# Two 64-row products at a time on the two halves of TensorE's array, in the experts stage of a mixture-of-experts kernel

## The chip, the cores and the metric

The kernel runs on one core of one Trainium2 chip. The time is device microseconds of one execution. The core has TensorE (in a profile PE for its products and PEld for its weight loads), VectorE (DVE), ScalarE (ACT), GpSimd (POOL) and SyncE (SP, which here only starts transfers). TensorE holds a stationary operand, which a weight load brings into its array of 128 by 128 cells, and streams the columns of a moving operand through it; the results add up in PSUM, eight banks of 512 floats in each of 128 partitions. ScalarE and VectorE read PSUM; GpSimd starts the indexed transfers.

## The reference, cut to what matters

Windows of audio become tokens of 192 numbers, one attention layer follows, and then a mixture of experts, which is the part that is changed:

```python
logits = jnp.einsum('gsd,de->gse', xg, w_router)
gate, idx = jax.lax.top_k(softmax(logits), 2)          # 2 of 8 experts for each token
...                                                     # dispatch: at most C slots of each expert in each group
expert_in = jnp.einsum('gsec,gsd->egcd', dispatch, xg)
h = jax.nn.relu(jnp.einsum('egcd,edf->egcf', expert_in, wi))    # wi: 8 experts, 192 x 768
expert_out = jnp.einsum('egcf,efd->egcd', h, wo)                # wo: 8 experts, 768 x 192
out = jnp.einsum('gsec,egcd->gsd', combine, expert_out)
```

64 sequences of 255 tokens are 16,320 tokens, and each goes to two experts.

## The kernel before, in words

A first stage (`attention`) makes tokens, attention, layer norm and routing, writes the normalized tokens to memory (each row once more with its last 64 numbers, so that it is 256 long) and loads all experts' weights into SBUF. The second stage (`experts`) goes through 93 blocks of slots: 83 blocks of 384 slots (three parts of 128) and then 10 of 256 (two parts), each block with one expert. For a block b:

1. SP loads the slots' table, and GpSimd gathers the token rows (`xrow`, three blocks ahead).
2. TensorE transposes them into `ps_xT` (line 1466): per part one 128x128 transpose for the first 128 numbers of a token and one for the last 64, which stand there twice. ScalarE takes the high part of the result (in the narrower format fp32r), and VectorE what is left of it, the low part: `xmain_hi`, `xmain_lo`, `xrest_hi`, `xrest_lo`. The weights are split in the same way (`wmain_hi`, `wmain_lo`; `wrest` holds the high part of the last 64 rows in partitions 0 to 63 and the low part in 64 to 127).
3. The hidden layer: six tiles (FT) of 128 of the 768 hidden numbers, each the sum of five products of 128 rows (line 1482): hi x hi, hi x lo and lo x hi of the first 128 rows, and two products with `wrest`. The tiles take turns in three PSUM banks (`ps_hid`). Behind each tile ScalarE makes relu's high part (`hid_hi`, line 1407) and then VectorE the low part (`hid_lo`, line 1445), and sets `hidden_lo_ready`.
4. The transposes of block b + 1.
5. The output: for each part j and each tile f one product of 384 columns (`hid_hi` is stationary, the high and the low part of `wo` stand side by side, line 1493) and one of 192 columns (`hid_lo` with the high part of `wo`, line 1495), into bank j of `ps_y`. ScalarE and VectorE scale the result by the gate into `yrow` (lines 1415 and 1453), and GpSimd adds it to the output by an indexed transfer (line 1376).

Every engine's list is written out in the order in which it runs. Semaphores join them: `y_ready` says that a block's output has left PSUM, `hidden_lo_ready` counts tiles that have left PSUM, `wo_lo_ready` and `xT_lo_ready` say that operands are split. What follows are the functions that the change touches.

## Time and profile before

| | |
|---|---|
| median of three runs | 1522.12 us (1520.97 to 1522.92) |
| the profiled execution | 1520.79 us, of which its span 1518.7 us |
| PE, PEld busy | 1430.2 and 1384.7 us, 9210 of each |
| DVE, ACT, POOL busy | 1094.5, 958.1, 1117.4 us |
| hidden products, line 1482 | 558 of each of five kinds, mean 329 to 336 ns |
| output products, lines 1493 and 1495 | 1614 of each, mean 363 and 250 ns |

How to read it: the duration of a product runs from its start to its modelled end and is longer than the distance from one product to the next, because they are pipelined. What a product costs TensorE is that distance, start to start. "PEclk" is TensorE's granted clock as a share of 2.4 GHz; 0.5 is its lower level, 1.2 GHz. The attention stage takes the first 505 us or so, the blocks nearly all of the rest.

### The profile page before, as it was taken

How to read it: one execution, taken by the hardware profiler on the slowest of the kernel's cores; microseconds unless marked ns; L12 is line 12 of the kernel's file. 1: busy time of each engine (PE TensorE's matmuls, PEld its weight loads, DVE VectorE, ACT ScalarE, POOL GpSimd, SP SyncE). 2: the span in 40 equal slices, each digit the busy share in tenths (PEclk: the TensorE clock that was granted, in tenths of full speed). 3: DMA queues.
4: the chain of work that ended last, by engine and by line, in shares of the span. 5: the costliest groups of instructions: out<-in, count | busy, mean ns of one | idle time of the engine just before them, and what ended most of it. 6: DMA issues, size and time to landing. Idle time of an engine off the chain costs nothing.

```text
span 1518.7 us, 30788 instructions
## 1 busy us (share of the span) xinstructions
PE 1430.2 (94%) x9210; PEld 1384.7 (91%) x9210; DVE 1094.5 (72%) x3132; ACT 958.1 (63%) x2136; POOL 1117.4 (74%) x899
## 2 busy tenths in 40 slices
PE   5899999899993499999999999999999999999997
PEld 4799898799982399999999999999999999999997
DVE  3589999888987467666666767676666667676775
ACT  1578888778883256565666666665656566666674
POOL 2127777677777478888888878788878887887784
PEclk8899999999996699999999999999999999999999
DMA  2346776445533245454544445454544444454453
GB/s 42 119 136 128 142 155 133 92 81 97 93 83 68 88 87 105 98 103 97 100 101 95 105 97 106 95 104 97 105 97 102 97 97 104 95 107 96 94 116 57
DMA packets 170917, 152.39 MB, mean 100 GB/s; under 512 B 56434, under 2 KB 147569, under 8 KB 170754
## 3 DMA queue, kind: packets, MB, share of 16 engines
q0 software_dynamic: 58816, 61.98, 25.1%
q1 hardware_dynamic: 111682, 88.44, 22.9%
q8 instruction: 75, 1.23, 0.4%
q14 instruction: 88, 0.72, 0.3%
q10 hardware_dynamic: 256, 0.02, 0.0%
HBM read 55.98 MB, written 57.80 MB: 75 GB/s over the span
## 4 chain that ended last, share of the span: by engine, by line
PE 65%; DVE 0%; issue 0%; DMA 0%; POOL 0%; SPq 0%; ACT 0%; DVEq 0%; ACTq 0%; POOLq 0%
PE ps_hid L1482 31%; PE ps_y L1493 21%; PE ps_y L1495 9%; PE ps_xT L1466 4%; POOL out L1376 0%; DMA xrow<-normalized_tokens,tab 0%; DMA tab<-slot_table 0%; DVE wout L1435 0%; DVE yrow L1453 0%; SPq L1342 0%; ACT wmain_hi L1391 0%; DVE xrest_lo L1423 0%; DVE wmain_lo L1429 0%; SPq L1339 0%; DVE xmain_lo L1422 0%
## 5 line engine op out<-in xcount | busy, mean ns | idle before, releaser
L1376 POOL DMA_INDIRECT out<-yrow,tab x269 | 427.8, 1590 | 122.1 <-issue 95.1
L1493 PE MATMUL ps_y<-wout,hid_hi 128*128 128x384 f32 x1614 | 472.1, 363 | 0.0
L1363 POOL DMA_INDIRECT xrow<-normalized_tokens,tab x269 | 373.9, 1390 | 94.6 <-issue 81.5
L1445 DVE SCALAR_TENSOR_TENSOR hid_lo<-ps_hid,hid_hi 128x384 fp32r<-128x384 f32 (+1 forms) x558 | 302.7, 543 | 186.2 <-ACT hid_hi L1407 186.1
L1495 PE MATMUL ps_y<-wout,hid_lo 128*128 128x192 f32 x1614 | 404.2, 250 | 0.0
L1407 ACT ACTIVATE hid_hi<-ps_hid 128x384 fp32r<-128x384 f32 (+1 forms) x558 | 268.2, 481 | 213.6 <-PE ps_hid L1482 213.6
L1495 PEld LDWEIGHTS ps_y<-wout,hid_lo 128*128 128x128 f32 x1614 | 308.4, 191 | 0.0
L1493 PEld LDWEIGHTS ps_y<-wout,hid_hi 128*128 128x128 f32 x1614 | 303.2, 188 | 0.0
L1058 POOL DMA_INDIRECT slot_table<-entry,idx x224 | 225.0, 1004 | 68.6 <-issue 65.7
L1415 ACT ACTIVATE yrow<-ps_y,tab 128x192 f32<-128x192 f32 x269 | 113.5, 422 | 149.2 <-PE ps_y L1495 147.8
L1482 PE MATMUL ps_hid<-xmain_hi,wmain_hi 128*128 128x384 f32 (+1 forms) x558 | 187.2, 336 | 2.4 <-DVE xrest_lo L1423 2.1
L1482 PE MATMUL ps_hid<-xmain_lo,wmain_hi 128*128 128x384 f32 (+1 forms) x558 | 184.1, 330 | 0.0
L1482 PE MATMUL ps_hid<-xmain_hi,wmain_lo 128*128 128x384 f32 (+1 forms) x558 | 184.1, 330 | 0.0
L1482 PE MATMUL ps_hid<-xrest_lo,wrest 128*128 128x384 f32 (+1 forms) x558 | 184.0, 330 | 0.0
L1482 PE MATMUL ps_hid<-xrest_hi,wrest 128*128 128x384 f32 (+1 forms) x558 | 183.8, 329 | 0.0
L1453 DVE SCALAR_TENSOR_TENSOR yrow<-ps_y,tab,yrow 128x192 f32<-128x192 f32 x269 | 103.2, 412 | 64.7 <-ACT yrow L1415 64.7
L362 POOL TENSOR_TENSOR rr<-vare,half 128x4 f32<-128x4 f32 x68 | 70.7, 1039 | 104.9 <-DVE vare L587 103.4
L1429 DVE TENSOR_TENSOR wmain_lo<-wi_main_all,wmain_hi 128x768 fp32r<-128x768 f32 x93 | 89.2, 959 | 55.6 <-ACT wmain_hi L1391 55.6
L1435 DVE TENSOR_TENSOR wout<-wo_all,wout 128x1152 fp32r<-128x1152 f32 x93 | 126.4, 1359 | 0.7 <-issue 0.6
L1482 PEld LDWEIGHTS ps_hid<-xmain_hi,wmain_hi 128*128 128x128 f32 x558 | 105.3, 189 | 4.3 <-issue 2.5
L1396 ACT ACTIVATE wout<-wo_all 128x1152 fp32r x93 | 108.6, 1168 | 0.0
L1482 PEld LDWEIGHTS ps_hid<-xmain_lo,wmain_hi 128*128 128x128 f32 x558 | 105.6, 189 | 0.0
(303 smaller groups left out, 2673.1 us busy)
## 6 DMA issues: line engine op xcount, KB each, us to landing
wrest<-wi_rest_all SPq DMA_DIRECT2D x93, 384.0 KB
out<-h SPq DMA_DIRECT2D x64, 192.0 KB, 4.6
normalized_tokens<-xn SPq DMA_DIRECT2D x64, 192.0 KB
p<-in_x SPq DMA_DIRECT2D x127, 64.0 KB
wo_all<-in_L_ffn_wo SPq DMA_DIRECT2D x8, 576.0 KB
xrow<-normalized_tokens,tab POOLq DMA_INDIRECT x269, 3.2
out<-yrow,tab POOLq DMA_INDIRECT x269
normalized_tokens<-xn SPq DMA_DIRECT2D x64, 64.0 KB
```

What stands on the lines that cost most here:

```text
L1058: pool.indirect_dma_start(self.tab_dram, bass.IndirectOffsetOnAxis(ap=self.idx[:, g % 2, i:i + 1], axis=0), self.entry[:, g % 2, i // TPG, ...
L1363: pool.indirect_dma_start(xrow[:, b % 3, j, :], None, xs_dram, bass.IndirectOffsetOnAxis(ap=tab[:, b % NTAB, j, 0:1].bitcast(I32), axis=0) ...
L1376: pool.indirect_dma_start(out, bass.IndirectOffsetOnAxis(ap=tab[:, b % NTAB, j, 0:1].bitcast(I32), axis=0), yrow[:, b % 2, j, :], None, bo ...
L1396: act.activation(wout[:, b % 2, :, 0, :], w.wo[:, bass.ds(at, FT * D)].rearrange("p (f d) -> p f d", f=FT), ACT.Copy).then_inc(wo_hi, 1)
L1407: act.activation(hid[0][:, f, 0:slots], ps_h[:, f % 3, 0:slots], ACT.Relu).then_inc(h_hi, 1)
L1415: act.activation(yrow[:, b % 2, j, :], ps_y[:, j, 0:D], ACT.Copy, scale=tab[:, b % NTAB, j, 1:2]).then_inc(y_half, 1)
L1435: dve.tensor_tensor(wout[:, b % 2, :, 1, :], w.wo[:, bass.ds(at, FT * D)].rearrange("p (f d) -> p f d", f=FT), wout[:, b % 2, :, 0, :].bit ...
L1445: dve.scalar_tensor_tensor(hid[1][:, f, slots], ps_h[:, f % 3, slots], 0.0, hid[0][:, f, slots].bitcast(F32), ALU.max, ALU.subtract).then_ ...
L1453: ins = dve.scalar_tensor_tensor(yrow[:, b % 2, j, :], ps_y[:, j, D:2 * D], tab[:, b % NTAB, j, 1:2], yrow[:, b % 2, j, :], ALU.mult, ALU.add)
L1482: ins = pe.matmul(ps_h[:, f % 3, slots], ww, xx[:, slots], start=(n == 0), stop=(n == len(terms) - 1))
L1493: pe.matmul(ps_y[:, j, 0:2 * D], slots_f[0], wout[:, b % 2, f, :, :].rearrange("p h d -> p (h d)"), start=(f == 0), stop=False)
L1495: ins = pe.matmul(ps_y[:, j, D:2 * D], slots_f[1], wout[:, b % 2, f, 0, :], start=False, stop=(f == FT - 1))
```

## The change

All of TensorE's work in the experts stage is made of products whose stationary operand has 64 rows: one reads partitions 0 to 63 and sits in the lower half of the array, one reads partitions 64 to 127 and sits in the upper half. They are issued in pairs, and the two of a pair write different PSUM banks.

- Hidden layer (`inner`): a tile's three products of the first 128 rows become three on one half and three on the other, and the last 64 rows are three products on one half alone (hi x hi, hi x lo, lo x hi), the upper half for odd tiles and the lower for even ones. Two tiles are worked on together: one pair is tile 1 on the upper half with tile 0 on the lower; later they change places.
- For this `wrest` is laid out anew: odd tiles' columns in partitions 64 to 127, even tiles' in 0 to 63, high part and low part side by side. Its making in the attention stage has half the columns (`high_rest`, `low_rest`).
- Transposes: 12 of 64 rows and 64 columns for a block of three parts, in place of 6 of 128.
- Output (`output_turns`): for each part and tile a product of the lower half and one of the upper half, in an order in which the two of a pair are never in the same part j.
- PSUM is one tensor of eight banks: transposes in 0 and 1, hidden tiles 0 to 5 in banks 0, 1, 2, 3, 7, 4, output parts in 5, 6, 7. New waits keep TensorE from starting in a bank that is still used: `hidden_first_halves_made` and `y_first_halves_made` are TensorE's own, before it goes on with a tile or part on the other half; the transposes wait for tiles 0 and 1 to have left, tile 4 for the output of the block before, and the fourth pair of the output for tile 4.

```diff
     def high_rest(self, act, e):
         act.wait_ge(self.rest_in, 32 * (e + 1))
-        act.activation(self.rest[:, e * F:(e + 1) * F], self.raw[:], ACT.Copy).then_inc(self.rest_hi, 1)
+        act.activation(self.rest[:, e * F:e * F + F // 2], self.raw[:], ACT.Copy).then_inc(self.rest_hi, 1)
...
-    ps_x = psum("ps_xT", [128, 2, 512])
-    ps_h = psum("ps_hid", [128, 3, 512])
-    ps_y = psum("ps_y", [128, J, 512])
+    banks = psum("ps_banks", [128, 8, 512])
+    ps_x, ps_y = banks[:, 0:2, :], banks[:, 5:8, :]
...
+    LOWER, UPPER = slice(0, 64), slice(64, 128)
+    TILE_BANK = (0, 1, 2, 3, 7, 4)
...
+            if b:
+                pe.wait_ge(h_lo, FT * (b - 1) + 2)
             for j in range(parts(b)):
                 for part in range(2):
-                    ins = pe.transpose(ps_x[:, part, j * 128:(j + 1) * 128],
-                                       xrow[:, b % 3, j, part * 128:(part + 1) * 128], ident[:])
+                    at = part * 64 * J + j * 64
+                    for half, rows in ((1, UPPER), (0, LOWER)):
+                        ins = pe.transpose(ps_x[:, half, at:at + 64], xrow[rows, b % 3, j, part * 128:(part + 1) * 128],
+                                           ident[rows, rows])
...
+        def main_terms(b, f, rows):
+            cols = slice(f * 128, (f + 1) * 128)
+            return [(wmain[a][rows, b % 2, cols], xmain[c][rows, 0:128 * parts(b)]) for a, c in PASSES]
+
+        def rest_terms(b, f, rows):
+            return [(wrest[rows, b % 2, a, f // 2, :], xrest[c][rows, 0:128 * parts(b)]) for a, c in PASSES]
+
+        def inner(b, both, terms, start=False, turned=False, stop=False):
+            upper, lower = both
+            pairs = zip(terms(b, upper, UPPER), terms(b, lower, LOWER))
+            for n, products in enumerate(pairs):
+                for tile, (ww, xx) in zip(both, products):
+                    ins = pe.matmul(banks[:, TILE_BANK[tile], 0:128 * parts(b)], ww, xx,
+                                    start=(start and n == 0), stop=(stop and n == 2))
...
+            if parts(b) == 3:
+                lower = [(1, 0, 3), (2, 0, 6), (0, 0, 6), (1, 3, 6)]
+            else:
+                lower = [(1, 0, 6), (0, 0, 6)]
+            upper = [(j, 0, FT) for j in range(parts(b))]
...
-            for f in range(FT):
-                wait(pe, h_lo, FT * b + f - 2)
...
-                    ins = pe.matmul(ps_h[:, f % 3, slots], ww, xx[:, slots], start=(n == 0), stop=(n == len(terms) - 1))
-                ins.then_inc(h_mm, 1)
+            inner(b, (1, 0), main_terms, start=True)
+            inner(b, (1, 0), rest_terms, turned=True)
+            inner(b, (3, 2), main_terms, start=True)
+            pe.wait_ge(h_turned, 6 * b + 2)
+            inner(b, (0, 1), main_terms, stop=True)
+            inner(b, (3, 2), rest_terms, turned=True)
+            wait(pe, y_ready, b)
+            inner(b, (5, 4), main_terms, start=True)
+            pe.wait_ge(h_turned, 6 * b + 4)
+            inner(b, (2, 3), main_terms, stop=True)
+            inner(b, (5, 4), rest_terms, turned=True)
             if b + 1 < NB:
                 transpose_x(b + 1)
+            pe.wait_ge(h_turned, 6 * b + 6)
+            inner(b, (4, 5), main_terms, stop=True)
             pe.wait_ge(wo_lo, b + 1)
-            wait(pe, y_ready, b)
...
+            for n in range(len(lower)):
+                if n < FT:
+                    pe.wait_ge(h_lo, FT * b + n + 1)
+                if n == 3 and parts(b) == 3:
+                    pe.wait_ge(h_lo, FT * b + 5)
+                if parts(b) == 3 and n in (6, 9, 12, 15):
+                    pe.wait_ge(y_turned, turned + n // 3 - 1)
...
+                for which, rows in ((0, LOWER), (1, UPPER)):
+                    j, f = (lower, upper)[which][n]
+                    pe.matmul(ps_y[:, j, 0:2 * D], hid[0][rows, f, j * 128:(j + 1) * 128],
+                              wout[rows, b % 2, f, :, :].rearrange("p h d -> p (h d)"),
+                              start=first_product(b, n, which, lower, upper), stop=False)
+                for which, rows in ((0, LOWER), (1, UPPER)):
+                    j, f = (lower, upper)[which][n]
...
+                    ins = pe.matmul(ps_y[:, j, D:2 * D], hid[1][rows, f, j * 128:(j + 1) * 128], wout[rows, b % 2, f, 0, :],
+                                    start=False, stop=done)
```

How the rows of TensorE's list change, first at the start of the hidden layer of a block of 384 slots. A row is the line, the instruction, the tile written and those read, and the output's partitions by columns; x2 are two such in a row. Before:

```order
L1482 MATMUL ps_hid<-xmain_hi,wmain_hi 128x384 [waits xT_lo_ready,hidden_lo_ready,wi_rest_in_1,wi_lo_ready]
L1482 MATMUL ps_hid<-xmain_lo,wmain_hi 128x384
L1482 MATMUL ps_hid<-xmain_hi,wmain_lo 128x384
L1482 MATMUL ps_hid<-xrest_hi,wrest 128x384
L1482 MATMUL ps_hid<-xrest_lo,wrest 128x384
L1482 MATMUL ps_hid<-xmain_hi,wmain_hi 128x384 [waits hidden_lo_ready]
```

And now (`ps_banks` is the one PSUM tensor; the two of an x2 row are the two halves of the array):

```order
L1500 MATMUL ps_banks<-xmain_hi,wmain_hi 128x384 [waits xT_lo_ready,wi_rest_in_0,wi_lo_ready]
L1500 MATMUL ps_banks<-xmain_hi,wmain_hi 128x384
L1500 MATMUL ps_banks<-xmain_lo,wmain_hi 128x384 x2
L1500 MATMUL ps_banks<-xmain_hi,wmain_lo 128x384 x2
L1500 MATMUL ps_banks<-xrest_hi,wrest 128x384 x2
L1500 MATMUL ps_banks<-xrest_lo,wrest 128x384 x2
L1500 MATMUL ps_banks<-xrest_hi,wrest 128x384 x2
L1500 MATMUL ps_banks<-xmain_hi,wmain_hi 128x384 x2
L1500 MATMUL ps_banks<-xmain_lo,wmain_hi 128x384 x2
L1500 MATMUL ps_banks<-xmain_hi,wmain_lo 128x384 x2
L1500 MATMUL ps_banks<-xmain_hi,wmain_hi 128x384 [waits hidden_first_halves_made]
```

Five products a tile have become nine pairs for two tiles, and a tile is complete only when it has been on both halves.

At the end of the hidden layer the transposes of the next block stood between the last tile and the output. Before:

```order
L1482 MATMUL ps_hid<-xrest_lo,wrest 128x384
L1466 MATMUL ps_xT<-ident,xrow 128x128 [waits xT_lo_ready,xrow_in_2]
L1466 MATMUL ps_xT<-ident,xrow 128x128 x5
L1493 MATMUL ps_y<-wout,hid_hi 128x384 [waits hidden_lo_ready,y_ready,wo_lo_ready]
L1495 MATMUL ps_y<-wout,hid_lo 128x192
```

And now, up to the second pair of the output:

```order
L1484 MATMUL ps_banks<-ident,xrow 128x64 [waits hidden_lo_ready,xT_lo_ready,xrow_in_0]
L1484 MATMUL ps_banks<-ident,xrow 128x64 x11
L1500 MATMUL ps_banks<-xmain_hi,wmain_hi 128x384 [waits hidden_first_halves_made]
L1500 MATMUL ps_banks<-xmain_hi,wmain_hi 128x384
L1500 MATMUL ps_banks<-xmain_lo,wmain_hi 128x384 x2
L1500 MATMUL ps_banks<-xmain_hi,wmain_lo 128x384 x2
L1560 MATMUL ps_banks<-wout,hid_hi 128x384 [waits hidden_lo_ready,wo_lo_ready]
L1560 MATMUL ps_banks<-wout,hid_hi 128x384
L1566 MATMUL ps_banks<-wout,hid_lo 128x192 x2
L1560 MATMUL ps_banks<-wout,hid_hi 128x384 [waits hidden_lo_ready]
```

The transposes stand before the last three pairs of tiles 4 and 5, the output follows these pairs directly, and `y_ready` is waited for earlier, before the first pair of tiles 4 and 5.

## Rows read from the trace of the kernel before

**Rows 1.** The page: engines' busy time, and the slices with the granted clock

```profile
PE 1430.2 (94%) x9210; PEld 1384.7 (91%) x9210; DVE 1094.5 (72%) x3132; ACT 958.1 (63%) x2136; POOL 1117.4 (74%) x899
...
PEclk8899999999996699999999999999999999999999
```

**Rows 2.** The page: shares of the chain that ended last

```profile
PE ps_hid L1482 31%; PE ps_y L1493 21%; PE ps_y L1495 9%; PE ps_xT L1466 4%; POOL out L1376 0%; DMA xrow<-normalized_tokens,tab 0%; DMA tab<-slot_table 0%; DVE wout L1435 0%; DVE yrow L1453 0%; SPq L1342 0%; ACT wmain_hi L1391 0%; DVE xrest_lo L1423 0%; DVE wmain_lo L1429 0%; SPq L1339 0%; DVE xmain_lo L1422 0%
```

**Rows 3.** The same chain in time: start us, us, what, instructions; one block

```profile
1004.59 5.23 PE ps_hid L1482 x30
1009.81 0.66 PE ps_xT L1466 x6
1015.57 5.23 PE ps_hid L1482 x30
```

**Rows 4.** Busy time by stretch (us, instructions, clock, DMA share, GB/s): one block; attention

```profile
1004.59:1015.57 10.98, 10.98 (x73) 10.95 (x73) 7.59 (x13) 6.77 (x13) 9.01 (x6) 1.00 0.49 100
...
100.00:460.00 360.00, 351.68 (x2167) 320.06 (x2167) 320.13 (x1570) 286.91 (x788) 268.82 (x267) 0.99 0.58 114
```

**Rows 5.** Timeline (start us, us, engine, instruction): products and loads, hidden layer

```profile
1005.49 0.33 PE L1482 MATMUL ps_hid<-xmain_lo,wmain_hi 128*128 128x384 f32 x1
1005.66 0.33 PE L1482 MATMUL ps_hid<-xmain_hi,wmain_lo 128*128 128x384 f32 x1
...
1005.67 0.19 PEld L1482 LDWEIGHTS ps_hid<-xrest_hi,wrest 128*128 128x128 f32 x1
```

**Rows 6.** Timeline: products and loads of the output

```profile
1003.28 0.36 PE L1493 MATMUL ps_y<-wout,hid_hi 128*128 128x384 f32 x1
1003.31 0.19 PEld L1495 LDWEIGHTS ps_y<-wout,hid_lo 128*128 128x128 f32 x1
1003.48 0.25 PE L1495 MATMUL ps_y<-wout,hid_lo 128*128 128x192 f32 x1
1003.49 0.19 PEld L1493 LDWEIGHTS ps_y<-wout,hid_hi 128*128 128x128 f32 x1
1003.57 0.36 PE L1493 MATMUL ps_y<-wout,hid_hi 128*128 128x384 f32 x1
```

**Rows 7.** Instructions of the set-up (ns min/median/max): loads of 96 rows

```profile
L678 PEld LDWEIGHTS ps_t<-wrc,gT x4: 188/190/192, 19.1 to 19.4; 96*128 96x128 f32 x4
L678 PEld LDWEIGHTS ps_o<-wo_x,vm_rep x4: 106/110/110, 26.9 to 27.2; 96*32 96x32 f32 x4
```

**Rows 8.** Timeline, the last hidden tile of a block on its way out of PSUM

```profile
1009.48 0.34 PE L1482 MATMUL ps_hid<-xrest_lo,wrest 128*128 128x384 f32 x1
...
1009.85 0.49 ACT L1407 ACTIVATE hid_hi<-ps_hid 128x384 fp32r<-128x384 f32 x1 [0.38 <-PE ps_hid L1482]
...
1010.38 0.56 DVE L1445 SCALAR_TENSOR_TENSOR hid_lo<-ps_hid,hid_hi 128x384 fp32r<-128x384 f32 x1 [0.31 <-ACT hid_hi L1407]
```

**Rows 9.** Timeline, two VectorE instructions in a row that read PSUM

```profile
529.12 0.55 DVE L1422 TENSOR_TENSOR xmain_lo<-ps_xT,xmain_hi 128x384 fp32r<-128x384 f32 x1
...
529.59 0.55 DVE L1423 TENSOR_TENSOR xrest_lo<-ps_xT,xrest_hi 128x384 fp32r<-128x384 f32 x1
```

**Rows 10.** Timeline, the last step of a block's output out of PSUM

```profile
1005.08 0.42 DVE L1453 SCALAR_TENSOR_TENSOR yrow<-ps_y,tab,yrow 128x192 f32<-128x192 f32 x1 [0.77 <-ACT yrow L1415]
```

**Rows 11.** Timeline of POOL, gathers of a block, and those behind a late start

```profile
1011.99 1.40 POOL L1363 DMA_INDIRECT xrow<-normalized_tokens,tab  x1 [0.30 <-issue]
1013.69 1.87 POOL L1363 DMA_INDIRECT xrow<-normalized_tokens,tab  x1 [0.31 <-issue]
...
1023.81 1.09 POOL L1363 DMA_INDIRECT xrow<-normalized_tokens,tab  x1 [0.31 <-issue]
1025.21 1.33 POOL L1363 DMA_INDIRECT xrow<-normalized_tokens,tab  x1 [0.31 <-issue]
```

**Rows 12.** The chain in time, starts of two blocks of 256 slots

```profile
1486.92 3.82 PE ps_hid L1482 x30
...
1494.64 3.81 PE ps_hid L1482 x30
```

More of the change, by code:

```diff
@@ L1332, in experts, with by_half, transposed @@
     block = ctx.enter_context(nc.Block())
+    LOWER, UPPER = slice(0, 64), slice(64, 128)
+    TILE_BANK = (0, 1, 2, 3, 7, 4)
+    def by_half(x, b):
+        return x[:, 0:128 * parts(b)].rearrange("p (j h c) -> p h j c", h=2, c=64)
+    def transposed(part, b):
+        at = part * 64 * J
+        return ps_x[:, :, at:at + 64 * parts(b)].rearrange("p h (j c) -> p h j c", c=64)
     @block.sync
@@ L1384, in high_x @@
             act.wait_ge(x_tr, b + 1)
-            act.activation(xmain[0][:, 0:128 * parts(b)], ps_x[:, 0, 0:128 * parts(b)], ACT.Copy)
-            act.activation(xrest[0][:, 0:128 * parts(b)], ps_x[:, 1, 0:128 * parts(b)], ACT.Copy).then_inc(x_hi, 1)
+            act.activation(by_half(xmain[0], b), transposed(0, b), ACT.Copy)
+            act.activation(by_half(xrest[0], b), transposed(1, b), ACT.Copy).then_inc(x_hi, 1)
         def high_wi(b):
@@ L1406, in _ @@
                 act.wait_ge(h_mm, FT * b + f + 1)
-                act.activation(hid[0][:, f, 0:slots], ps_h[:, f % 3, 0:slots], ACT.Relu).then_inc(h_hi, 1)
+                act.activation(hid[0][:, f, 0:slots], banks[:, TILE_BANK[f], 0:slots], ACT.Relu).then_inc(h_hi, 1)
             if b + 1 < NB:
@@ L1444, in _ @@
                 dve.wait_ge(h_hi, FT * b + f + 1)
-                dve.scalar_tensor_tensor(hid[1][:, f, slots], ps_h[:, f % 3, slots], 0.0, hid[0][:, f, slots].bitcast(F32),
+                dve.scalar_tensor_tensor(hid[1][:, f, slots], banks[:, TILE_BANK[f], slots], 0.0, hid[0][:, f, slots].bitcast(F32),
                                          ALU.max, ALU.subtract).then_inc(h_lo, 1)
@@ L1468, in transpose_x @@
             ins.then_inc(x_tr, 1)
+        def main_terms(b, f, rows):
[10 more added lines that the diff above has]
+                                    start=(start and n == 0), stop=(stop and n == 2))
+                    if turned and n == 2:
+                        ins.then_inc(h_turned, 1)
+                    if stop and n == 2:
+                        ins.then_inc(h_mm, 1)
@@ new lines, in output_turns, with first_product @@
+        def output_turns(b):
+            if parts(b) == 3:
[3 more added lines that the diff above has]
+            upper = [(j, 0, FT) for j in range(parts(b))]
+            return [[(j, f) for j, first, end in runs for f in range(first, end)] for runs in (lower, upper)]
+        def first_product(b, n, which, lower, upper):
+            j = (lower, upper)[which][n][0]
+            return all(run[i][0] != j for run in (lower, upper) for i in range(n))
@@ L1470, in _, with last_product, turns_before @@
+        def last_product(b, n, which, lower, upper):
+            j = (lower, upper)[which][n][0]
+            return all(run[i][0] != j for run in (lower, upper) for i in range(n + 1, len(lower)))
+        def turns_before(b):
+            return sum({3: 4, 2: 2}[parts(i)] for i in range(b))
         transpose_x(0)
         for b in range(NB):
-            slots = slice(0, 128 * parts(b))
             pe.wait_ge(wi_lo, b + 1)
@@ L1484, in _ @@
             if b + 1 < NB:
                 transpose_x(b + 1)
+            pe.wait_ge(h_turned, 6 * b + 6)
+            inner(b, (4, 5), main_terms, stop=True)
             pe.wait_ge(wo_lo, b + 1)
-            wait(pe, y_ready, b)
-            for j in range(parts(b)):
-                for f in range(FT):
-                    if j == 0:
-                        pe.wait_ge(h_lo, FT * b + f + 1)
-                    slots_f = [part[:, f, j * 128:(j + 1) * 128] for part in hid]
-                    pe.matmul(ps_y[:, j, 0:2 * D], slots_f[0], wout[:, b % 2, f, :, :].rearrange("p h d -> p (h d)"),
-                              start=(f == 0), stop=False)
-                    ins = pe.matmul(ps_y[:, j, D:2 * D], slots_f[1], wout[:, b % 2, f, 0, :],
-                                    start=False, stop=(f == FT - 1))
-                ins.then_inc(y_mm, 1)
+            lower, upper = output_turns(b)
@@ new lines, in _ @@
+            turned = turns_before(b)
+            for n in range(len(lower)):
[5 more added lines that the diff above has]
+                    pe.wait_ge(y_turned, turned + n // 3 - 1)
+                if parts(b) == 2 and n == 6:
+                    pe.wait_ge(y_turned, turned + 2)
+                for which, rows in ((0, LOWER), (1, UPPER)):
[5 more added lines that the diff above has]
+                    j, f = (lower, upper)[which][n]
+                    done = last_product(b, n, which, lower, upper)
+                    ins = pe.matmul(ps_y[:, j, D:2 * D], hid[1][rows, f, j * 128:(j + 1) * 128], wout[rows, b % 2, f, 0, :],
+                                    start=False, stop=done)
+                    if done:
+                        ins.then_inc(y_mm, 1)
+                    elif parts(b) == 3 and (n, which) in ((2, 0), (5, 1), (8, 0), (11, 1)) or parts(b) == 2 and n == 5:
+                        ins.then_inc(y_turned, 1)
```

25 lines of the change are left out of this document (12 added, 13 removed).

## The prediction

> **What bounds the kernel now.** I read the page first, then the chain of waits in order of time, then the busy time of one block, and last the timeline of single products. The page has PE busy for 94% of the span [rows 1], and of the chain that ended last the lines 1482, 1493, 1495 and 1466 are 65%, every other line next to nothing [rows 2]. In time, one block of 384 slots takes 15.57 - 4.59 = 10.98 us: 5.23 of hidden products, 0.66 of transposes, about 5.1 of output [rows 3]. In that block PE is busy for all of its 10.98 us at the full granted clock (1.00, which is 2.4 GHz); DVE has 7.59, ACT 6.77, POOL 9.01 [rows 4]. So TensorE's stream is the bound, and what counts is the distance from one product to the next. In the hidden layer it is 0.173 us (5.23/30; the rows show 0.17) [rows 3, 5]. In the output a product of 384 columns and one of 192 take 0.285 us together (0.20 + 0.09), not 0.173 x 1.5 = 0.26 [rows 6]. The reason is the weight load: the load of the next 384-column product starts only when the 192-column product does (1003.49 against 1003.48). A load of 32 columns lasts 110 ns and one of 128 columns 190, so 96 columns cost 80 ns and 128 columns occupy the load path for 0.107 us [rows 7]; six transposes in 0.66 us are 0.11 each, the same limit [rows 3]. A short product does not cover its load, a 384-column product does.
>
> **The change, part by part, for a block of 384 slots.** A pair is two products on the two halves. I first take a pair to cost what one full product cost.
>
> 1. Hidden layer. Before 6 x 5 = 30 products; now 9 groups of 3 pairs = 27 pairs. 30 - 27 = 3 products at 0.173: -0.52 us.
> 2. Output. 18 slots (3 parts x 6 tiles) of 384 + 192 columns before, 18 slots of pairs now: 0 if each half loads and streams for itself.
> 3. Transposes. 6 before, 6 pairs now with 64 columns each; the load still has 128 columns, so 0.11 a pair: 0. Bounds: -0.3 if load and stream shrink with the height, +0.65 if all 12 loads queue.
> 4. The new wait in the output. Its fourth pair (n = 3) writes the bank of hidden tile 4, so tile 4 must have left PSUM. Before, the last tile's last product started at 1009.48, ScalarE at 1009.85, VectorE at 1010.38 for 0.56: out at 1010.94, 1.46 us behind the start of that product [rows 8], and transposes and five output slots covered it. Now the transposes stand ahead of the last pairs and three output slots cover it. Count from T, the start of the last hidden pair: first output pair T + 0.17, load of the second slot T + 0.35 (under the 192-column pair), of the fourth T + 0.35 + 2 x 0.285 = T + 0.92. Tile 4 is out at T + 1.46, with 0.04 for the signal T + 1.50. TensorE stands still for 0.58 us. Tile 5, complete at the same time, follows 0.47 later, as VectorE's instructions do when one follows the other [rows 9]: T + 1.46 + 0.47 = 1.93, and the sixth slot wants it at T + 1.50 + 0.57 = 2.07. So the wait is paid once: +0.58. Behind it stand 15 slots of the output and the whole next block; nothing else of TensorE's list can pass. Bounds: +0.45 (no signal time, an output that starts late by itself) to +0.75.
> 5. The other new waits. TensorE's own signals (first halves made) come a product's 0.33 us after the last start [rows 5] and are asked for after 3 pairs, 0.52 us, or after transposes: 0. The transposes at pair 24 want tiles 0 and 1 out: they are complete with pair 12, last start 11 x 0.173 = 1.91, out at 1.91 + 1.46 + 0.47 = 3.84, wanted by a load at 23 x 0.173 = 3.98: 0, with 0.14 to spare. `y_ready` stands before pair 16, wanted at 14 x 0.173 = 2.4; before, the block's last VectorE step ended at 1005.08 + 0.42 = 1005.50, 1.1 us into the next block [rows 10], and now two parts end with the last slot, so some 0.4 later: 1.5, 0 with 0.9 to spare.
> 6. ScalarE and VectorE do the same columns per block, in other banks: 0, under PE (7.59 of 10.98). In the attention stage `high_rest` and `low_rest` have half the columns, eight times each, where PE is busy for 351.68 of 360 us [rows 4]: 0.
> 7. GpSimd. Its six transfers are busy 9.01 us a block [rows 4] with 0.3 between them, 10.8 of 10.98: it is the next bound, just hidden. The gathers of 1.40 and 1.87 us were 1.09 and 1.33 when they came later against VectorE [rows 11], so it can do about 10.0. No cost while the block stays near 11 us.
>
> Sum for a block: -0.52 + 0.58 = +0.06 us. Times 83 blocks: +5 us. The 10 blocks of 256 slots last 94.64 - 86.92 = 7.72 us; their 30 products take 3.82, 0.12 each with one wait of 0.2 in it [rows 12]. There 3 products less are -0.36, that old wait is gone, and the last tile is waited for by some 0.3: -0.2 each, -2 us. The last output leaves 0.4 later. In all +4 us on the profiled execution's 1520.8, which is 1.3 below the median of the runs: 1526 us.
>
> **Whether a pair costs one product.** No row of before has two products of 64 rows, so this is bounded. From below: rows 7 show a load of 96 rows by 128 columns at 190 ns, the same as 128 rows have in the output (0.19) [rows 6], so height doesn't shorten a load; if it did by half after all, the output slot would fall to 0.173 + 0.09 = 0.26. From above: all 54 and 72 products one behind the other. Between the two I take full overlap, the value next to the rows of whole products, since each half has its own partitions to read and its own bank to write; the other values are the rivals.
>
> A load overlaps a running product on the same rows in rows 5 (load of 1005.67, product of 1005.66). The Trainium skill, "TensorE: Matmul & The Clock Gate", Packing small matmuls, says that loads overlap running products only when the row group differs; the trace disagrees for whole loads. The Trainium skill, "TensorEngine Tiling (Array Packing)", Key Properties, says that different tiles of the array can load and multiply in parallel; no run here shows it yet. By it the sum is the 1526 above, and without it the third rival.
>
> **Rivals.**
>
> A, faster: height does shorten loads. Half loads of 0.054 us hide under the 192-column pair: output slots 18 x -0.025 = -0.45, transposes -0.3, the wait longer by 0.08: -0.6 a block on my +0.06, so 1526 - 56 = 1470; if the halves only part-way loosen each other, 1495. For it: a clear bound by loads in the output. Against it: rows 7.
>
> B, slower: the loads of one list go out strictly in order. A load of the lower half then stands behind the upper half's product that is itself still waiting. In the hidden layer 0.173 us has room for two steps; in the output one turn is load, product of 384, the other half's load 0.03 to 0.09 later, and again: a slot of 0.285 + 0.03 to 0.09. That is 18 x 0.084 = 1.5 a block less 0.25 (the wait is partly used up), +1.27, with the small blocks +8: about +115 us, 1640; at the low end +0.4 a block, 1560. It decides from the first slot in which the upper product starts 0.03 behind the lower. Middle 1600. For it: in rows 5 and 6 no load ever starts before the product ahead of it has. Against it: there only one spare place for weights exists, which would show the same.
>
> C, slower: one load path for both halves. Two loads of 0.107 in each hidden pair: 27 x 0.216 = 5.83; 12 transposes 1.30; 18 slots of four loads 7.8. 14.9 in place of 10.98: +3.9 x 83 = 326, small blocks +42: 1890. For it: rows 6 and 7 show the path as the output's limit already. Against it: the two halves' weights come from different partitions.
>
> D: no overlap at all, the change doing not what it says: 54 x 0.173 + 36 x 0.285 + 1.3 = 20.9 a block, 2400.
>
> **Chances.** My case 0.47, with its own range 1505 to 1550 (the wait's bounds, -0.13 and +0.17 a block, are -11 and +14 us; a few ns for each of 63 pairs would be +20). A 0.13, B 0.20, C 0.12, D 0.03, anything else 0.05. This kernel's measurement can tell some 0.2%, 3 us, from no change. My case gives 0.14 faster, 0.08 same, 0.25 slower, since unseen costs of pairs can only add; with the rivals and the rest halved between both signs faster is 0.14 + 0.13 + 0.03 = 0.30, same 0.08, slower 0.62. The range 1480 to 1690 holds my case, half of A, nearly all of B and half of the rest: 0.76 to 0.8.
>
> **What the changed profile would show.** Right: TensorE's stream has pairs whose starts are within 0.03 us, every 0.17 us in the hidden layer; 27 pairs end after 4.7 us; the block has one hole of about 0.6 us before the fourth output slot, released by VectorE's `hid_lo`, and lasts 11.0 us; the granted clock stays 1.00. Wrong: starts of loads spaced 0.107 throughout (C), output slots over 0.30 (B) or below 0.27 (A), no hole (then step 4 is wrong and the time is 1480), another wait named above 0.1 us a block (step 5), or POOL never idle and its queue late (step 7).

## The result, and the profile after

| | before | after |
|---|---|---|
| median of the runs shown, us | 1522.92 (1520.97 to 1524.95) | 1514.57 (1513.05 to 1515.83) |
| profiled execution, us | 1520.79 | 1515.55 |
| its span, us | 1518.7 | 1513.6 |
| one block of 384 slots, us | 10.98 | 10.94 |

The ratio is 0.9946, 95% interval 0.9931 to 0.9961: faster by 0.5%, 8.3 us between the medians and 5.2 between the two profiled executions. 1526 was forecast, 4 us slower; the sign is wrong.

The page after, answering to [rows 1] and [rows 2]: engines' busy time, the slices' granted clock, the chain that ended last.

```profile
PE 1389.6 (92%) x15208; PEld 1328.9 (88%) x15208; DVE 1073.1 (71%) x3132; ACT 915.7 (60%) x2136; POOL 1095.2 (72%) x899
...
PEclk9899999999996599999999999999999999999999
...
PE 57%; DVE 4%; ACT 3%; issue 1%; DMA 1%; POOL 0%; SPq 0%; DVEq 0%; POOLq 0%; ACTq 0%
```

The clock is as before. PE has 40 us less of busy time, but the span is only 5 shorter: DVE and ACT now own 7% of the chain. Where they come in is seen in the chain in order of time, one block, answering to [rows 3] (start us, us, what):

```profile
1001.96 4.21 PE ps_banks L1500 x48
1006.18 0.31 PE ps_banks L1484 x10
1006.49 0.68 PE ps_banks L1500 x6
1007.18 0.49 ACT hid_hi L1422
1007.66 0.02 issue
1007.69 0.57 DVE hid_lo L1459
1008.26 0.14 issue
1008.39 0.45 PE ps_banks L1560 x2
...
1012.91 4.19 PE ps_banks L1500 x48
```

The block lasts 12.91 - 1.96 = 10.95 us (10.94 in the median of 80). 48 products in 24 pairs take 4.2, as 24 whole ones did (24 x 0.173 = 4.16). From the first transpose the chain is 0.31 + 0.68 to the end of the last hidden pair; then it leaves TensorE for ScalarE's and VectorE's copies of the fifth hidden tile and comes back 1.2 us later. The same place in the timeline, answering to [rows 6] and [rows 8] (x2 merges the two halves):

```profile
1006.74 0.39 PE L1500 MATMUL ps_banks<-xmain_hi,wmain_lo 64*128 64x384 f32 x2
...
1007.16 0.87 ACT L1422 ACTIVATE hid_hi<-ps_banks 128x384 fp32r<-128x384 f32 x2 [0.60 <-PE ps_banks L1500]
1007.17 0.41 PE L1560 MATMUL ps_banks<-wout,hid_hi 64*128 64x384 f32 x2
...
1007.46 0.41 PE L1560 MATMUL ps_banks<-wout,hid_hi 64*128 64x384 f32 x2
...
1007.69 1.02 DVE L1459 SCALAR_TENSOR_TENSOR hid_lo<-ps_banks,hid_hi 128x384 fp32r<-128x384 f32 x2 [0.45 <-ACT hid_hi L1422]
...
1008.36 0.21 PEld L1560 LDWEIGHTS ps_banks<-wout,hid_hi 64*128 64x128 f32 x2 [0.63 <-DVE hid_lo L1459]
1008.39 0.45 PE L1560 MATMUL ps_banks<-wout,hid_hi 64*128 64x384 f32 x2 [0.43 <-DVE hid_lo L1459]
```

T, the last hidden pair, starts at 1006.74. The second and third output slots start 0.285 us apart, as before. The fourth would start at 1007.74 and starts at 1008.39: a hole of 0.65 us, where 0.58 was forecast. Busy time in the whole block (columns as in [rows 4]) has it too: PE 10.51 of 10.94.

```profile
1000.80:1011.74 10.94, 10.51 (x141) 10.31 (x140) 7.40 (x14) 6.32 (x13) 8.77 (x7) 1.00 0.48 101
```

The waits on PE between 700 and 1430 us name no other:

```profile
PE ps_banks L1560 <- DVE hid_lo L1459: 28.8, 67, 0.4
```

Block by block: 3 products fewer, -0.52; the transposes and the way back from them, -0.20 (from the first transpose to the next product 0.572 us before and 0.344 after, -0.23, of which the products behind them give 0.03 back); the hole with its weight load, +0.68. Sum -0.04, x 83 = -3.3. The small blocks take 7.54 us for 7.72: -1.7. That is the 5.1 us of the spans.

### The profile page after: what moved, and what is told of

It reads as the page before. It is cut to its first block, busy times and chain, and to the rows that moved or that the text cites. A ratio compares the mean times of both kernels' runs of the same rounds, so it can differ in the third digit from the quotient of the medians.

```text
span 1513.6 us, 42775 instructions
## 1 busy us (share of the span) xinstructions
PE 1389.6 (92%) x15208; PEld 1328.9 (88%) x15208; DVE 1073.1 (71%) x3132; ACT 915.7 (60%) x2136; POOL 1095.2 (72%) x899
## 4 chain that ended last, share of the span: by engine, by line
PE 57%; DVE 4%; ACT 3%; issue 1%; DMA 1%; POOL 0%; SPq 0%; DVEq 0%; POOLq 0%; ACTq 0%
PE ps_banks L1500 29%; PE ps_banks L1560 19%; PE ps_banks L1566 8%; DVE hid_lo L1459 3%; ACT hid_hi L1422 3%; PE ps_banks L1484 2%; POOL out L1391 0%; DMA out<-yrow,tab 0%; DMA xrow<-normalized_tokens,tab 0%; DVE wout L1449 0%; DVE yrow L1467 0%; ACT wmain_hi L1406 0%; DMA tab<-slot_table 0%; DVE wmain_lo L1443 0%; DVE xrest_lo L1437 0%
## 5 line engine op out<-in xcount | busy, mean ns | idle before, releaser
L1560 PE MATMUL ps_banks<-wout,hid_hi 64*128 64x384 f32 x3228 | 483.8, 359 | 36.5 <-DVE hid_lo L1459 35.6
L1566 PE MATMUL ps_banks<-wout,hid_lo 64*128 64x192 f32 x3228 | 451.1, 247 | 0.0
L1459 DVE SCALAR_TENSOR_TENSOR hid_lo<-ps_banks,hid_hi 128x384 fp32r<-128x384 f32 (+1 forms) x558 | 277.3, 539 | 221.2 <-ACT hid_hi L1422 221.1
L1560 PEld LDWEIGHTS ps_banks<-wout,hid_hi 64*128 64x128 f32 x3228 | 351.6, 184 | 56.0 <-DVE hid_lo L1459 52.3
L1422 ACT ACTIVATE hid_hi<-ps_banks 128x384 fp32r<-128x384 f32 (+1 forms) x558 | 237.3, 478 | 245.8 <-PE ps_banks L1500 245.8
L1566 PEld LDWEIGHTS ps_banks<-wout,hid_lo 64*128 64x128 f32 x3228 | 357.2, 187 | 0.0
L1500 PE MATMUL ps_banks<-xmain_hi,wmain_hi 64*128 64x384 f32 (+1 forms) x1116 | 217.8, 346 | 2.3 <-DVE xrest_lo L1437 2.1
L1500 PE MATMUL ps_banks<-xmain_hi,wmain_lo 64*128 64x384 f32 (+1 forms) x1116 | 207.8, 327 | 0.0
L1500 PE MATMUL ps_banks<-xmain_lo,wmain_hi 64*128 64x384 f32 (+1 forms) x1116 | 207.5, 327 | 0.0
L1500 PE MATMUL ps_banks<-xrest_hi,wrest 64*128 64x384 f32 (+1 forms) x1116 | 198.8, 329 | 0.0
```

Source lines behind the costliest of these rows:

```text
L1422: act.activation(hid[0][:, f, 0:slots], banks[:, TILE_BANK[f], 0:slots], ACT.Relu).then_inc(h_hi, 1)
L1459: dve.scalar_tensor_tensor(hid[1][:, f, slots], banks[:, TILE_BANK[f], slots], 0.0, hid[0][:, f, slots].bitcast(F32), ALU.max, ALU.subtrac ...
L1500: ins = pe.matmul(banks[:, TILE_BANK[tile], 0:128 * parts(b)], ww, xx, start=(start and n == 0), stop=(stop and n == 2))
L1560: pe.matmul(ps_y[:, j, 0:2 * D], hid[0][rows, f, j * 128:(j + 1) * 128], wout[rows, b % 2, f, :, :].rearrange("p h d -> p (h d)"), start=f ...
L1566: ins = pe.matmul(ps_y[:, j, D:2 * D], hid[1][rows, f, j * 128:(j + 1) * 128], wout[rows, b % 2, f, 0, :], start=False, stop=done)
```

## The experiments

Where not said otherwise, a time is a median and the ratio is to runs of the kernel before on the same chip, whose medians were 1521.1 to 1522.7. Differences to the changed kernel are taken from its median of 1514.57.

**e1: the transposes alone, in the kernel before.**

```
- pe.transpose(ps_x[:, part, 128 columns], xrow[:, ...], ident[:])
+ for half, rows in ((1, UPPER), (0, LOWER)):
+     pe.transpose(ps_x[:, half, 64 columns], xrow[rows, ...], ident[rows, rows])
```

> The kernel before, with the transposes alone made of 64 rows, two at a time, as in the change; hidden and output products stay whole. Theory 1: the changed kernel's block gained its 0.2 us at the transposes, because a fp32 transpose is paced by the columns that it streams (64 in place of 128). Then the gap from the first transpose to the first output product falls from 0.572 to about 0.38, each of 83 blocks gets 0.2 us shorter and the kernel takes 1523 - 16 = 1507 us. Rival: the transposes are paced by their load of 128 columns, as step 3 of the prediction had it, and what was gained is due to their new place between pairs: no change, 1523 us. The Trainium skill, 'TensorEngine Tiling (Array Packing)', Key Properties, says that a change of the tiling mode drains TensorE; this kernel has two such changes a block. By it, with one product's time from start to end (0.33 us) lost at each, less what is hidden: up to +0.3 each, 1523 + 50 - 16 = 1557 us.

Measured 1529.02, ratio 1.0049 (1.0035 to 1.0063): slower. Timeline, around the transposes:

```profile
1013.50 0.34 PE L1494 MATMUL ps_hid<-xrest_lo,wrest 128*128 128x384 f32 x1
1013.77 0.59 PE L1478 MATMUL ps_xT<-ident,xrow 64*128 64x64 f32 x12
1014.29 0.45 PE L1505 MATMUL ps_y<-wout,hid_hi 128*128 128x384 f32 x1
1014.58 0.25 PE L1507 MATMUL ps_y<-wout,hid_lo 128*128 128x192 f32 x1
```

The transposes did get shorter: 0.52 us from the first of them to the output, for 0.57. But the first starts 0.27 behind the last hidden product and not 0.17, the second pair 0.11 behind the first and not 0.06, and the two products behind them are late as well (0.29 apart, 0.26 before). The block is 0.09 us longer (11.07, the median). With 6 pairs 0.28 shorter (e11, e12), the two changes of height, from products of 128 rows to products of 64 rows and back, cost 0.37 together, 0.18 each. Both of my prices, -16 and no change, were wrong; the tiling rule of the Trainium skill ("TensorEngine Tiling (Array Packing)", Key Properties), named above, had the sign.

**e2: whole output products in the changed kernel.**

```
- for n ...: pairs of 64 rows, lower half in the order 1, 2, 0, 1; upper 0, 1, 2
+ for j in range(parts(b)):
+     for f in range(FT): wait h_lo (j == 0); two products of 128 rows
```

> The changed kernel with whole products of 128 rows in the output layer, in the order of before (part 0 first, tiles 0 to 5), one h_lo wait for each tile; hidden products and transposes stay in pairs. It separates the hole from the pairs. Theory 1: the hole before the fourth output pair (0.65 us) is due to what stands in front of tile 4's copies, three slots; with whole products tile 4 is wanted one slot later, tile 5 two slots later, so the hole is about 0.3 and the block 0.35 shorter: 1515 - 29 = 1486 us. Rival, the tiling rule of the Trainium skill ('TensorEngine Tiling (Array Packing)', Key Properties: changing the mode drains TensorE): two drains a block; the one in front of the output is covered by nothing, up to +0.33 each, and the kernel is back at 1515 or above.

1512.72, ratio 0.9938 (0.9923 to 0.9953), hardly below the changed kernel. The hole shrinks (a block's largest distance between two output products is 0.28 us, 0.68 in the changed kernel), but the block is 10.89 and not 10.6: 0.3 went into the two changes of height, as the rival had it. They are seen in the timeline: in the median the first output product starts 0.26 us behind the last hidden pair and the second 0.28 behind the first, for 0.17 and 0.20 where the height stays, and the next block's first two pairs are late in the same way.

**e3: whole transposes in the changed kernel.**

```
- 12 transposes of 64 rows, in pairs
+ 6 transposes of 128 rows, same place
```

> The changed kernel with the transposes alone undone: six of 128 rows, in the same place between the 24th and the 25th hidden pair. Theory 1 (streamed columns pace them): six at 0.108 in place of six pairs at 0.057, +0.3 from first transpose to next product, +0.3 x 83 = +25, less what the wait on tile 4 gives back: nothing, since that wait counts from the last hidden pair, so 1540 us. Rival (the load paces both, the gain is due to the place): +0, 1515 us. If changing the height of the products drains TensorE, up to +0.6 more a block: 1590.

1567.01, ratio 1.0298 (1.0282 to 1.0314): 52 us over the changed kernel, where 25 were expected and up to 75 by the drain. Chain, transposes and last hidden pairs:

```profile
1006.62 0.81 PE ps_banks L1483 x6
1007.43 0.77 PE ps_banks L1499 x6
```

0.81 + 0.77 for 0.31 + 0.68 of the changed kernel. The block is 0.57 longer; 0.28 are the six longer transposes, 0.29 two changes of height, 0.15 each.

**e4: no output part in a bank of a late hidden tile.**

```
- ps_y = banks[:, 5:8, :]            # parts 0, 1, 2
+ part j in bank (2, 5, 6)[j]        # tiles 4 and 5 leave banks 7 and 4
+ a signal when part 0 has left bank 2, waited for before tile 3's first product
- lower = [(1, 0, 3), (2, 0, 6), (0, 0, 6), (1, 3, 6)]
+ lower = [(1, 0, 4), (2, 0, 6), (0, 0, 6), (1, 4, 6)]
+ upper = [(2, 0, 2), (0, 0, 6), (1, 0, 6), (2, 2, 6)]
```

> The changed kernel with the output's parts in other banks (2, 5 and 6 in place of 5, 6 and 7), so that no part shares a bank with hidden tiles 4 and 5, and with an order of the 18 output pairs in which tile 4 is wanted at the seventh slot and tile 5 at the eighth. All products are the same, in number and size. Theory 1: the hole of 0.65 us in front of the fourth output pair is the whole price of the change, and TensorE remains the bound: 83 x 0.65 = 54 us go, 1515 - 54 = 1461 us, a block of 384 slots 10.3. Rival: GpSimd's six transfers a block, 10.0 to 10.8 us by step 7 of the prediction, take the place of the hole: a block stays at 10.5 to 10.8, 1480 to 1503 us, with PE waiting for rows that the gather brings or for y_ready.

1464.33, ratio 0.9618 (0.9604 to 0.9633). The large block falls to 10.26 us in the median, near the forecast of theory 1 (10.3), with no wait. The small ones rose from 7.54 to 8.4. The chain there:

```profile
1411.63 0.34 DVE yrow L1472
1412.01 2.42 PE ps_banks L1507 x36
...
1420.39 0.34 DVE yrow L1472
1420.77 2.41 PE ps_banks L1507 x36
```

The hidden products wait for VectorE to add part 0: my own new wait, which these blocks don't need, since their parts lie in banks 5 and 6. 83 x -0.68 + 10 x 0.8 = -48, for 50 measured; the first block also starts 1.6 us earlier in this trace.

**e5: one wait in front of the fourth slot.**

```
- pe.wait_ge(h_lo, FT * b + 4)
- pe.wait_ge(h_lo, FT * b + 5)
+ pe.wait_ge(h_lo, FT * b + 5)
```

> The changed kernel; in front of the fourth output pair TensorE waits once, for the fifth tile (which holds the fourth too), where it waits twice in a row in the change. The hole was forecast at 0.58 us and came out at 0.65 to 0.68; two causes are possible. Theory 1: 0.06 is ScalarE's copy, which starts 0.37 us behind the second product of the pair and not behind the first (they are 0.057 apart), and 0.07 is the second of two waits in a row (the load starts 0.116 us after VectorE's end; 0.04 after a single wait in the blocks before the change). With one wait the load starts 0.04 to 0.05 after VectorE's end, 83 x 0.07 = -6 us: 1509. Rival: the two waits cost nothing, since the first is over long before, and the signal itself takes 0.116 us to a weight load that finds the array idle: 1515 us, no change.

1507.07, ratio 0.9896 (0.9881 to 0.9911): 7.5 us less than the changed kernel. Timeline:

```profile
1004.17 1.02 DVE L1459 SCALAR_TENSOR_TENSOR hid_lo<-ps_banks,hid_hi 128x384 fp32r<-128x384 f32 x2 [0.45 <-ACT hid_hi L1422]
...
1004.79 0.19 PEld L1558 LDWEIGHTS ps_banks<-wout,hid_hi 64*128 64x128 f32 x2 [0.56 <-DVE hid_lo L1459]
```

The load starts 0.054 us after VectorE's first instruction ends (the median of the blocks), 0.115 in the changed kernel. So the second of two waits in a row costs 0.06, though the first is long fulfilled; theory 1 held. Other runs agree: e2 and e9, with one wait there, have 0.053 and 0.054, and e3, e8 and e11, with two, 0.116. The block is 0.10 shorter (10.84); the other 0.04 comes with the two products of a pair lying closer (the last pair 0.015 us apart against 0.05), so that ScalarE starts sooner behind the first. Why they lie closer in this kernel isn't known.

**e6: the halves' transposes one half behind the other.**

```
- for j, part: for half in (UPPER, LOWER): transpose
+ for half in (UPPER, LOWER): for part, j: transpose
```

> The changed kernel with the twelve transposes in another order: first the six of the upper half, one behind the other, then the six of the lower half. In the change a half's next transpose starts 0.062 us after its last (0.108 before the change for one of 128 rows), and both halves run at once. Theory 1: each half is paced by its own stream of 64 columns, 0.057 to 0.062, and two in a row on the same half don't overlap: twelve take 0.7 us, from first transpose to next product 0.344 + 0.35 = 0.70, and the kernel 1515 + 83 x 0.35 = 1544 us. Rival 1: something both halves share paces them (one list, one start every 0.03 us) and the order doesn't matter: 0.344 as before, 1515 us. Rival 2, step 3 of the prediction: on one half alone the load of 128 columns paces them, 0.107 each: 1.3 us, 1515 + 80 = 1595 us.

1517.04, ratio 0.9974 (0.9959 to 0.9988), 2.5 us over the changed kernel. Theory 1 of this run fell, but not for rival 1's reason. Timeline:

```profile
1006.06 0.53 PE L1484 MATMUL ps_banks<-ident,xrow 64*128 64x64 f32 x9
1006.40 0.42 PE L1500 MATMUL ps_banks<-xmain_hi,wmain_hi 64*128 64x384 f32 x1
1006.42 0.35 PE L1484 MATMUL ps_banks<-ident,xrow 64*128 64x64 f32 x3
1006.58 0.41 PE L1500 MATMUL ps_banks<-xmain_hi,wmain_hi 64*128 64x384 f32 x1
```

The upper half is done with its six and back at hidden products at 1006.40, while the lower half, which began 0.12 us later, still has three transposes to start and is back at hidden products at 1006.58. So the hidden product of 1006.40 started ahead of three transposes that stand before it in TensorE's list. Within a half the distance is 0.06 us. Each half is paced by itself and they may be 0.18 us apart; the hole in the output takes up the difference (0.51 us in place of 0.68). ScalarE takes tile 4 from 0.38 us behind the first product of the last pair, 0.20 behind the second: the tile's signal does not wait for the other half.

**e7: e4, with the small blocks freed of the wait.**

```
- if j == 0: ins.then_inc(y0_out, 1)
+ if j == 0 and parts(b) == 3: ins.then_inc(y0_out, 1)
```

> The kernel of e4 with one wait less in the small blocks. In e4 the 83 blocks of 384 slots fell from 10.94 to 10.24 us, but the ten blocks of 256 slots rose from 7.55 to about 8.3: there TensorE waited before tile 3's first product for part 0 of the output to leave, though in these blocks part 0 isn't in bank 2. Here only the large blocks' part 0 is signalled and waited for. Theory 1: the small blocks come back to 7.5 us, 10 x 0.8 = -8 us, 1464 - 8 = 1456 us. Rival: the small blocks are held by GpSimd or VectorE now that the large ones end earlier, the wait only moves: 1462 to 1464 us.

1457.36, ratio 0.9581 (0.9567 to 0.9594). Small blocks 7.55 us again. A large block is 10.26 us in the median, 10.24 in the one below. Of the versions that compute everything this is the fastest, 57 us (3.8%) below the changed kernel. Its chain in time, and busy time of the same block:

```profile
1001.32 4.24 PE ps_banks L1507 x48
1005.57 0.35 PE ps_banks L1491 x10
1005.91 0.65 PE ps_banks L1507 x6
1006.57 5.00 PE ps_banks L1568 x36
1011.56 1.54 PE ps_banks L1507 x16
```

```profile
1001.32:1011.56 10.24, 10.24 (x143) 10.24 (x141) 7.40 (x13) 6.32 (x14) 8.41 (x7) 1.00 0.54 110
```

The chain never leaves TensorE, and PE and its loads are busy for all of the 10.24 us.

**e8 and e10: output products of 192 columns both times**, with 64 rows in pairs (e8) and 128 rows (e10). Both leave the weights' second half out.

```
- pe.matmul(ps_y[:, j, 0:2 * D], hid[0]..., wout[..., both halves])
+ pe.matmul(ps_y[:, j, 0:D], hid[0]..., wout[..., 0, :])
```

> The changed kernel with the first product of each output slot cut from 384 to 192 columns (the weights' second half is left out of it, and VectorE reads the first half of each bank twice), so that a slot is two products of 192 columns on each half of the array, and two loads of 64 rows x 128 columns. It asks what paces a product whose stream is shorter than its load, and whether a load of 64 rows is shorter than one of 128. Theory 1: the load paces it, 0.107 us at any height (0.285 = 0.173 + 0.107 + 0.005 before and after the change): a slot is 2 x 0.107 = 0.214, 18 x -0.071 = -1.28 a block, 1515 - 106 - small blocks 10 x 0.85 = 1400 us if GpSimd lets it, whose floor of 10.0 us a block caps the gain at 83 x 0.94 = 78: 1430 us. Rival A of the prediction (half the height, half the load): 0.093 each, a slot of 0.187.

> The kernel before with the first product of each output slot cut from 384 to 192 columns, as in e8 (the weights' second half is left out of it, and VectorE reads the first half of each bank twice). In e8 two products of 192 columns with loads of 64 rows took 0.223 us, 0.112 each, and 0.173 + 0.112 is the whole slot of 0.285. Theory 1: a load of 128 columns takes 0.107 to 0.112 at either height, so here a slot is 0.22 too: 18 x -0.065 = -1.17 a block, capped by GpSimd near 10.0 us a block: 1523 - 80 = 1443 us. Rival (loads of 64 rows were the slower ones, or queued in pairs): slots under 0.21, or above 0.24.

e8: 1434.66, ratio 0.9431 (0.9416 to 0.9446); e10: 1431.30, ratio 0.9403 (0.9387 to 0.9419). Output products in the timeline, e10 and then e8:

```profile
1007.13 0.28 PE L1493 MATMUL ps_y<-wout,hid_hi 128*128 128x192 f32 x1
1007.24 0.27 PE L1495 MATMUL ps_y<-wout,hid_lo 128*128 128x192 f32 x1
1007.35 0.27 PE L1493 MATMUL ps_y<-wout,hid_hi 128*128 128x192 f32 x1
```

```profile
1007.15 0.30 PE L1560 MATMUL ps_banks<-wout,hid_hi 64*128 64x192 f32 x2
1007.26 0.30 PE L1565 MATMUL ps_banks<-wout,hid_lo 64*128 64x192 f32 x2
1007.37 0.31 PE L1560 MATMUL ps_banks<-wout,hid_hi 64*128 64x192 f32 x2
```

Both have one every 0.112 us, 0.223 a slot: a load of 128 columns takes that long at either height, and 0.173 + 0.112 is the slot of 0.285. Rival A is dead. GpSimd's cap, which both expectations had, isn't there: e10's block takes 9.88 us (10.98 - 18 x 0.062 = 9.86), with PE busy throughout and POOL for 8.05, below the floor of 10.0 from [rows 11]. e8's takes 10.00: there only the 15 slots behind the hole count, 10.94 - 15 x 0.062 = 10.01, since the three in front of it only make it wider.

**e9: the hidden layer alone in pairs.**

```
  hidden products in pairs as in the change
+ transposes and output products of 128 rows, as before
```

> The hidden layer alone in pairs of 64 rows, with the change's order and banks; transposes and output products whole, in the order of before. It isolates step 1 and tests a price that e1, e2 and e3 showed: each place where TensorE goes from products of 128 rows to products of 64 rows, or back, costs some 0.17 to 0.18 us (e1: six transpose pairs 0.29 shorter, two such places, the stretch 0.07 longer; e3: the transposes' stretch +0.63, of which 6 x 0.047 are the longer transposes). Here a block has four such places (output to hidden, hidden to transposes, transposes to hidden, hidden to output). Theory 1: -0.52 (27 pairs for 30 products) + 4 x 0.175 + 0.18 (what was left of the wait on tile 4 in e2) = +0.36 a block, x 83 = +30, small blocks +1.5: 1522.5 + 31 = 1554 us. Rival: the price belongs to the transposes (fp32, another kind of product), of which this kernel has them on both sides as e3 had: two places at 0.3, none at the output; -0.52 + 0.6 + 0.1 = +0.18, 1538 us. Without any such price: -0.52 + 0.18, 1495 us.

1564.89, ratio 1.0292 (1.0275 to 1.0309): slower by 44 us, 31 were expected, 15 by the rival. The block is 11.49 us. Chain:

```profile
1002.43 4.39 PE ps_banks L1499 x44
1006.82 0.81 PE ps_banks L1483 x6
1007.63 0.72 PE ps_banks L1499 x6
```

The waits on tiles 4 and 5 add 0.25 to 0.28 here. 11.49 - 10.98 + 0.52 - 0.25 = 0.78 for four changes of height, 0.19 each, and two of them stand at the output, where the rival had none: the last output product to the next block's first pair takes 0.18 us for 0.09, and the pair behind it 0.28 for 0.20.

**e11 and e12: every transpose made twice**, in the changed kernel and in the one before.

```
- for j in range(parts(b)):
+ for j in 2 * list(range(parts(b))):
```

> The changed kernel with every transpose made twice, to the same place (the second time writes the same values again), so that the price of one more pair of transposes can be read as a slope, without its neighbours. Theory 1 (step 3 of the prediction was wrong: a pair of 64 rows costs 0.062 us, as two transposes of one half follow each other in the trace, and not 0.11): 6 x 0.062 x 83 + 4 x 0.062 x 10 = +33 us, 1515 + 33 = 1548. Rival (step 3 right, the gain sits at the borders to the hidden products): 6 x 0.108 x 83 + 4 = +58, 1573 us.

> The kernel before with every transpose of 128 rows made twice, to the same place. Theory 1: 0.108 us each, 6 x 0.108 x 83 + 4 x 0.108 x 10 = +58, 1522 + 58 = 1580 us; with e11's slope this gives what six pairs in place of six transposes are worth, 0.28 us a block. Rival (the transposes of 128 rows pay their 0.11 only once, at the border to the products behind them): a slope of 0.06, 1555 us.

e11: 1549.73, ratio 1.0180 (1.0163 to 1.0197), +35.1 over the changed kernel. e12: 1581.80, ratio 1.0395 (1.0378 to 1.0413), +59.3 over the median of before in that comparison. Over 6 x 83 + 4 x 10 = 538 more of them, a pair costs 0.065 us, a whole transpose 0.110; by the blocks' medians (11.30 for 10.94, 11.66 for 10.98) it is 0.060 and 0.113. Theory 1 held in both. The chains' steps, e11 and then e12:

```profile
1013.49 0.71 PE ps_banks L1484 x23
```

```profile
1007.07 1.31 PE ps_xT L1466 x12
```

## Why the prediction was wrong

**Step 1, 27 pairs for 30 products, -0.52: right**, and with it that a pair costs one product. Rivals C and D fell with the first row of pairs, B with the output's slots of 0.285; e6 shows that the halves don't even keep in step. The Trainium skill, "TensorEngine Tiling (Array Packing)", Key Properties, had said that tiles load and multiply in parallel; the trace agrees, 24 pairs in 4.2 us.

**Step 2, output slots 0: right**, 0.285 before and after, and for the reason given (e8, e10).

**Step 3, "I take 0.11 a pair: 0": wrong, and this is the step that turned the sign.** It measured -0.27 for the six pairs (6 x 0.045, e11 and e12; -0.32 by their blocks), -0.20 with their borders, x 83 = -17 us. The step's own lower bound, -0.3, reached that far, but the sum took 0. The prediction said that six transposes at 0.11 are at "the same limit" as the output's loads, the load of 128 columns. The two numbers agree, but the limits aren't the same. The rows that would have told stand in the kernel before: the transposes' own load beside a hidden product's (ns min/median/max), and below them the transposes' load after.

```profile
L1466 PEld LDWEIGHTS ps_xT<-ident,xrow x538: 138/140/230, 515.2 to 1498.5; 128*128 128x128 f32 x180
```

```profile
L1482 PEld LDWEIGHTS ps_hid<-xmain_hi,wmain_hi x558: 186/188/330, 518.9 to 1505.3; 128*128 128x128 f32 x186
```

```profile
L1484 PEld LDWEIGHTS ps_banks<-ident,xrow x1076: 134/138/222, 514.9 to 1492.2; 64*128 64x128 f32 x180
```

A transpose's load is 48 ns shorter than a product's of the same size, at either height, so it wasn't at the 0.112 limit. What is left is that its 128 streamed columns held it, and the change halves these; this is argued from the rows, since no run changed the columns alone. [Rows 7], from which 0.107 came, are loads of products. Whether a pair is now held by its 64 columns or by that shorter load (0.112 - 0.048 = 0.064, an estimate from these rows) isn't settled either.

**Step 4, the new wait, +0.58: mechanism, place and releaser right, size +0.10 short**, +8 us. 0.06 of it is the second wait in a row (e5). The rest is that the step counted from T, the pair's first product, and ScalarE starts 0.37 us behind the second, 0.05 later. The reach of the bounds, 0.75, held it. That it is the whole of what the change pays is shown by e4 and e7, where it is gone and the block is 0.68 shorter.

**Steps 5 and 6: right**; no other wait in the waits' view. One reading in step 5 is off without effect: 1005.50 is 0.9 us into the block that starts at 1004.59, not 1.1. **Step 7**: the cost, none, was right; the floor of 10.0 us was not one, as e10's 9.88 shows. POOL's busy time fell with the block, from 9.01 to 8.41 (e7) and 8.05 (e10), so a sum of its transfers at one block length was no floor for a shorter one. For the small blocks -0.2 was forecast and -0.17 measured.

-0.20 + 0.10 a block is -8 us, the distance from +4 to the profiled -5. That the time came within 12 us of the forecast is in part luck: 17 us of one error stood against 8 of the other. The chances leaned to the slower side "since unseen costs of pairs can only add"; the unseen term was a gain.

**What no step had: the height itself.** A change of height costs 0.15 (e3), 0.18 (e1) or 0.19 us (e9) (with -0.32 for the six pairs 0.13 in e3 and 0.20 in e1), which is why e1 and e9 are slower than the kernel before although each takes something away. The change pays it nowhere in the blocks, since all that it touches has 64 rows. The Trainium skill, "TensorEngine Tiling (Array Packing)", Key Properties, says that changing the tiling mode drains TensorE; the trace agrees in that each costs, but 0.15 to 0.19 is about half of a product's 0.33 from start to end, not a whole.

Not settled: the medians differ by 8.3 us and the profiled executions by 5.2; the interval (-5.9 to -10.5, the ratio's by 1522.9) doesn't quite hold the latter, and what the blocks show explains 5.

## What to carry to other kernels

Two instructions with the same distance needn't have the same limit: read the load's own duration for each kind of product before a price is carried from one to the other. Where all of a stretch can go to 64 rows, pairs cost what whole products cost and break up the steps more finely, but a mixture pays 0.15 to 0.19 us at each change of height. And when a change reorders banks, list for each bank who leaves it last and how many slots stand in front of its next writer: here three slots were too few by 0.65 us a block, and other banks for the same products gave 57 us.

## What the runs showed of the hardware that was not expected

- The two products of a pair start 3 to 57 ns apart, a distance that differs between kernels and stages (in the changed kernel it grows from 30 to 57 ns in the hidden layer's first pairs and then stays); the pairs' rate, 0.173 us, doesn't depend on it. ScalarE starts on tile 4 0.37 us behind the later product in the changed kernel and 0.38 behind the earlier in e6. Both fit a signal that comes with the tile's own product; which half a row belongs to isn't in the trace.
- A half may run 0.18 us ahead of the other, through transposes and into products, and its product may start ahead of the other half's that stand before it in the list (e6).
- A second wait directly behind a first, both on VectorE's signal, delays a weight load by 0.06 us (0.116 against 0.054 behind VectorE's end; e5).
- A load of 128 columns holds products of 192 columns to 0.112 us apart, at 64 rows as at 128 (e8, e10).
